# Layer-1 products of VectorE summed step by step in two chains

## The diff under test

VectorE no longer writes its 16 products of a group to slots. Each field's 128 x 128 block is multiplied out of PSUM by its x0 column and added to one of two running sums by one scalar_tensor_tensor; the first chain starts from the bias, the second with a multiply alone. The last step of each chain writes to a slot of `prods`. A step waits until the step two before it is done. `prods` holds 23 slots of ScalarE, two of the chains and one of the first sum: tensor_reduce sums 12 slots (before 21) and then 14 (before 20). The ring of `yd` counts steps instead of blocks.

```diff
--- before.py
+++ after.py
@@ -58,9 +58,11 @@
 NA0, ND0 = OWNERS[:HALF].count("A"), OWNERS[:HALF].count("D")
 YA, YD = 4, 2
 assert NA * GROUPS % YA == 0 and ND * GROUPS % YD == 0 and JB * BLOCKS >= F > JB * (BLOCKS - 1)
-S_BIAS = JB * HALF
-S_HALF = S_BIAS + 1
-S_SUM = S_HALF + F - JB * HALF
+CHAINS = 2
+STEPS = JB * ND
+S_HALF = JB * NA0
+S_CHAIN = F - STEPS
+S_SUM = S_CHAIN + CHAINS
 SLOTS = S_SUM + 1
 L0_TILES, L0_PRODS = 4, 2
 
@@ -78,7 +80,7 @@
 
 def slot_of(q):
 
-    return JB * q if q < HALF else S_HALF + JB * (q - HALF)
+    return JB * OWNERS[:q].count("A")
 
 
 def uses_before(i, ring, x):
@@ -125,6 +127,7 @@
         x1l = sb("x1l", [P, COLS], F32R)
         prods = sb("prods", [P, H, SLOTS])
         b1 = sb("b1", [P, H])
+        chain = sb("chain", [P, CHAINS, H])
         x2t = sb("x2t", [P, GROUPS, H])
         diag = sb("diag", [P, 2, GB, F1])
         gram = sb("gram", [P, F1, B])
@@ -138,6 +141,7 @@
 
         w0ab = gram[0:K0, 0:4, :].rearrange("p j b -> p (j b)")[:, 0:2 * T0 * H].rearrange("p (i n) -> p i n", i=2)
         after = prods[:, :, :].rearrange("p h s -> p (h s)")
+        assert SLOTS * H >= 2 * HID1 + HID1 // P * HID2
         wt1 = after[:, 0:2 * HID1].rearrange("p (i n) -> p i n", i=2)
         wt2 = after[:, 2 * HID1:2 * HID1 + HID1 // P * HID2].rearrange("p (i n) -> p i n", i=HID1 // P)
 
@@ -154,7 +158,7 @@
         bias_in, mlp0_in, mlp_in, out_done = sem("bias_in"), sem("mlp0_in"), sem("mlp_in"), sem("out_done")
         gathered = [sem(f"gathered{i}") for i in range(2)]
         tile_in = [sem(f"tile_in{i}") for i in range(L0_TILES)]
-        bias2d_ready, bias_laid = sem("bias2d_ready"), sem("bias_laid")
+        bias2d_ready = sem("bias2d_ready")
         w0_ready = sem("w0_ready")
         w1h_ready, w1_split = sem("w1h_ready"), sem("w1_split")
         rows_ready = sem("rows_ready")
@@ -344,7 +348,7 @@
                     wait_done(pe, ya_used, NA * n + k - YA + 1)
                 else:
                     out, ready = yd[(ND * g + k) % YD], yd_ready
-                    wait_done(pe, yd_used, ND * n + k - YD + 1)
+                    wait_done(pe, yd_used, JB * (ND * n + k - YD + 1))
                 fields = fields_of(q)
                 cols = slice(fields[0] * H, (fields[-1] + 1) * H)
                 xs, out = slice(g * P, (g + 1) * P), out[:, 0:len(fields) * H]
@@ -443,29 +447,36 @@
 
         @block.vector
         def _(dve):
-            def multiply(c, g, q):
-
-                n, k, fields = GROUPS * c + g, OWNERS[:q].count("D"), fields_of(q)
-                w, slot, at = len(fields), slot_of(q), g * F1 + fields[0]
+            def multiply_add(c, g, q):
+
+                n, k = GROUPS * c + g, OWNERS[:q].count("D")
                 dve.wait_ge(yd_ready, ND * n + k + 1)
-                if k in (0, ND0):
-
-                    wait_done(dve, sums_done, 2 * n + (1 if k else 0) - 1)
-                dve.tensor_tensor(prods[:, :, slot:slot + w].rearrange("p h j -> p j h"),
-                                  yd[(ND * g + k) % YD][:, 0:w * H].rearrange("p (j h) -> p j h", h=H),
-                                  turned(c)[:, at:at + w].rearrange("p (j o) -> p j o", o=1).to_broadcast([P, w, H]),
-                                  ALU.mult).then_inc(yd_used, 1)
+                for i, j in enumerate(fields_of(q)):
+                    step = JB * k + i
+                    wait_done(dve, yd_used, STEPS * n + step - CHAINS + 1)
+                    product = yd[(ND * g + k) % YD][:, i * H:(i + 1) * H]
+                    x = turned(c)[:, g * F1 + j:g * F1 + j + 1]
+                    run = chain[:, step % CHAINS, :]
+                    if step == STEPS - CHAINS:
+                        wait_done(dve, sums_done, 2 * n)
+                    out = run if step < STEPS - CHAINS else prods[:, :, S_CHAIN + step % CHAINS]
+                    if step == 1:
+                        dve.tensor_scalar(out, product, x, None, ALU.mult).then_inc(yd_used, 1)
+                    else:
+                        dve.scalar_tensor_tensor(out, product, x, run if step else b1[:, :],
+                                                 ALU.mult, ALU.add).then_inc(yd_used, 1)
 
             def sum_half(c, g, half):
 
                 n = GROUPS * c + g
                 dve.wait_ge(ya_used, NA * n + (NA if half else NA0))
-                dve.wait_ge(yd_used, ND * n + (ND if half else ND0))
                 if half:
+                    dve.wait_ge(yd_used, STEPS * (n + 1))
                     dve.wait_ge(sums_done, 2 * n + 1)
                     wait_done(dve, g_done, n - GROUPS + 1)
                     src, out = prods[:, :, S_HALF:SLOTS], x2t[:, g, :]
                 else:
+                    wait_done(dve, sums_done, 2 * n)
                     src, out = prods[:, :, 0:S_HALF], prods[:, :, S_SUM]
                 dve.tensor_reduce(out, src, AX.X, ALU.add).then_inc(sums_done, 1)
 
@@ -484,7 +495,7 @@
                     for half in range(2):
                         own = [q for q in range(half * HALF, (half + 1) * HALF) if OWNERS[q] == "D"]
                         for q in own:
-                            multiply(c, g, q)
+                            multiply_add(c, g, q)
                             if q != own[0]:
                                 continue
                             if nxt and (g, half) == (GROUPS - 1, 1):
@@ -512,8 +523,6 @@
             for i in range(T0):
                 multiply0(dve, 0, i)
             dve.wait_ge(bias_in, 3 * 16)
-            dve.tensor_copy(prods[:, :, S_BIAS], b1[:, :]).then_inc(bias_laid, 1)
-            dve.wait_ge(bias_laid, 1)
             split_x1(0, FRONT, x1h_front, x1_front)
             chunk(0, False, True)
             with dve.Fori(1, CHUNKS - 1) as c:
```

## The computation

```python
def _cin_layer(X0, Xi, W, b):              # X0 [512, 39, 16], W [128, 39 * Fi]
    Wr = W.reshape(H, F0_, Fi)
    return jnp.einsum('hjk,bjd,bkd->bhd', Wr, X0, Xi) + b[None, :, None]

e = jnp.stack([tbl_f[ids[:, f]] for f in range(39)], axis=1)
Xi, res = e, []
for W, b in ((W0, b0), (W1, b1), (W2, b2)):
    Xi = _cin_layer(e, Xi, W, b)
    res.append(Xi.sum(axis=2))
z = jnp.concatenate(res, axis=1)
h = jnp.concatenate([z, dense_ctx], axis=1)
h = jnp.maximum(h @ W_top1 + b_top1, 0.0)
h = jnp.maximum(h @ W_top2 + b_top2, 0.0)
y = h @ W_top3
```

## The kernel as it stood

| | before |
|---|---|
| median of 3 runs | 742.18 us |
| profiled execution | 741.41 us |
| its span | 739.6 us |
| TensorE busy | 679.3 us (92%) |
| VectorE busy | 641.2 us (87%) |
| ScalarE busy | 508.6 us (69%) |
| GpSimd busy | 365.8 us (49%) |

### One profiled run, no edit

One profiled execution on the slowest core, in us unless ns is written; L12 is line 12 of the kernel. 1 busy time (PEld: TensorE's weight loads), 2 busy tenths in 40 slices (PEclk: granted clock), 3 DMA queues, 4 the chain that ended last, 5 costly groups with the idle time before them and its releaser, 6 DMA issues.

```text
span 739.6 us, 12810 instructions
## 1 busy us (share of the span) xinstructions
PE 679.3 (92%) x2978; PEld 466.5 (63%) x2978; DVE 641.2 (87%) x444; ACT 508.6 (69%) x1629; POOL 365.8 (49%) x351
## 2 busy tenths in 40 slices
PE   0279999999999999999999999999999999888998
PEld 0147767667676767676767676676767666665443
DVE  0339999999999999999999999999999999999000
ACT  0227778777787878787877787777878787876002
POOL 6767774747464655656564747474643233000000
PEclk9999999999999999999999999999999999999999
DMA  6345322121222213030212121212222020000100
GB/s 202 95 118 189 98 48 81 47 81 47 67 60 65 63 34 94 8 103 20 93 35 81 47 80 47 81 47 68 60 68 58 31 77 3 2 15 2 57 0 1
DMA packets 28092, 45.71 MB, mean 62 GB/s; under 512 B 5968, under 2 KB 9424, under 8 KB 27817
## 3 DMA queue, kind: packets, MB, share of 16 engines
q1 hardware_dynamic: 20249, 39.06, 17.2%
q10 hardware_dynamic: 2704, 5.11, 2.8%
q0 software_dynamic: 5120, 1.32, 1.9%
HBM read 40.36 MB, written 5.11 MB: 61 GB/s over the span
## 4 chain that ended last, share of the span: by engine, by line
PE 58%; DVE 18%; issue 18%; DMA 2%; DVEq 1%; POOL 0%; ACT 0%; SPq 0%
PE acc L328 8%; DVE prods L454 8%; PE ya L351 7%; DVE x2t L470 6%; PE ya L352 6%; PE ya L353 6%; PE yd L351 6%; PE yd L353 5%; PE yd L352 5%; PE yd L419 5%; DVE prods L470 3%; PE misc L335 3%; PE misc L313 3%; DMA x_rows<-x 1%; DMA tiles<-x_rows 1%
## 5 line engine op out<-in xcount | busy, mean ns | idle before, releaser
L572 ACT ACTIVATE prods<-ya,x0t 128x128 f32<-128x128 f32 x1472 | 455.5, 495 | 138.4 <-PE ya L353 104.8
L454 DVE TENSOR_TENSOR prods<-yd,x0t 128x512 f32<-128x512 f32 x256 | 267.5, 1125 | 9.8 <-PE yd L353 9.8
L351 PE MATMUL ya<-w1h,x1h 128*128 128x512 f32 (+1 forms) x384 | 207.4, 540 | 0.0
L198 POOL TENSOR_TENSOR prod<-tiles,x0a 120x512 f32<-120x512 f32 x105 | 137.4, 1309 | 122.7 <-PE acc L328 115.7
L470 DVE TENSOR_REDUCE prods<-prods 128x128 f32<-128x2688 f32 x64 | 187.2, 2925 | 0.0
L258 POOL DMA_INDIRECT emb<-in_tables,rows x160 | 162.0, 1012 | 38.7 <-issue 30.3
L470 DVE TENSOR_REDUCE x2t<-prods 128x128 f32<-128x2560 f32 x64 | 178.5, 2789 | 0.1
L352 PE MATMUL ya<-w1l,x1h 128*128 128x512 f32 (+1 forms) x384 | 147.8, 385 | 0.0
L353 PE MATMUL ya<-w1h,x1l 128*128 128x512 f32 (+1 forms) x384 | 147.6, 384 | 0.0
L328 PE MATMUL acc<-prod,w 120*128 120x512 f32 x224 | 115.9, 602 | 9.7 <-DVE prod L198 9.7
L351 PE MATMUL yd<-w1h,x1h 128*128 128x512 f32 x256 | 106.5, 416 | 16.7 <-DVE prods L454 16.6
(11 more groups left out here) (66 smaller groups left out, 312.4 us busy)
## 6 DMA issues: line engine op xcount, KB each, us to landing
tiles<-x_rows SPq DMA_DIRECT2D x112, 240.0 KB, 3.2
w<-in_w SPq DMA_DIRECT2D x2, 2496.0 KB, 11.0
x_rows<-x ACTq DMA_DIRECT2D x16, 312.0 KB
x0a<-x_rows SPq DMA_DIRECT2D x48, 80.0 KB
emb<-in_tables,rows POOLq DMA_INDIRECT x160, 2.4
prods<-in_W_top SPq DMA_DIRECT2D x2, 512.0 KB, 4.1
gram<-in_w0ab SPq DMA_DIRECT2D x1, 840.0 KB, 6.5
x<-in_W_top SPq DMA_DIRECT2D x1, 256.0 KB, 2.5
```

The lines of the kernel that those rows point to most:

```text
L198: engine.tensor_tensor(prod0[:, i % L0_PRODS, :], tiles[:, slot, :], x0a[:, :], ALU.mult).then_inc(prod0_ready, 1)
L351: pe.matmul(out, x1h[:, xs], w1h[:, cols], start=True, stop=False)
L454: dve.tensor_tensor(prods[:, :, slot:slot + w].rearrange("p h j -> p j h"), yd[(ND * g + k) % YD][:, 0:w * H].rearrange("p (j h) -> p j h" ...
L572: mm = act.activation(prods[:, :, slot_of(q) + i], ya[(NA * g + k) % YA][:, i * H:(i + 1) * H], ACT.Copy, scale=turned(c)[:, g * F1 + j:g ...
```

## Timing with the edit

New time over old: 0.952, so faster.

The changed kernel took 706.08 us (median of 4 runs, 705.25 to 708.72) against 742.47 us (median of 4) for the kernel before, run beside it: ratio 0.952, 95% interval 0.950 to 0.955.

What follows compares the result with a forecast made beforehand. It took VectorE to bound the steady part, with gains ending at TensorE's floor: 17 us in some 13 chunks, about 3 and 7 in the last two, 0.8 at the end, 28 less 6 for waits, giving 720 us, range 710 to 735.

Steps and rivals of the forecast that it cites:

- VectorE bounds the kernel before: Steady part: VectorE busy for all of both 160 us stretches, while TensorE and ScalarE have slack.
- The sums lose 2.04 us a group: VectorE's two sums per 128 rows, cut to 12 and 14 slots: 1.22 and 0.82 us less, 2.04 us a group.
- A fused step of 128 elements costs 0.20 to 0.29 us: VectorE's sixteen multiply-and-add steps out of PSUM: 200 to 290 ns each, 3.2 to 4.6 us a group.
- break-even: Step cost at which VectorE's group gains nothing: (4.18 + 2.04) / 16 = 389 ns.
- Two chains hide a step's latency: VectorE's running sums: waiting for the step two before, at 287 ns latency plus a semaphore, should not slow the pitch.
- the slower side that the prediction named: VectorE steps at 430 ns, chain wait not hidden: 0.66 us more a group, kernel 784 us; chance of slower 0.09.
- TensorE alone needs 38.0 us a chunk: TensorE's own floor: matmuls 27.3, layer-0 6.0, gram 2.8 and layout work, 38.0 us against a 39.3 us chunk.
- a gram step: Part of TensorE's floor: four a chunk at about 0.7 us each, 2.8 us.
- The gain of a chunk: Some 13 chunks, limited by TensorE's floor: at most 1.3 us each, 17 us.
- Six us taken off for waits left in TensorE's stream: Deduction from the summed 28 us gain for waits that stay in TensorE's stream: 6 us.
- The last two chunks gain about 3 and 7 us: Last two chunks, lacking layout and then layer-0 matmuls, held by VectorE alone: about 3 and 7 us gained.
- The final sum gives 0.8 us more: End of the kernel: the shorter final sum adds 0.8 us to the gain.

## Looking back

### Why the direction was right and the size wrong

**The main cause.** VectorE set the pace before, and the change shortens its two sums of a group of 128 rows from 21 and 20 slots to 12 and 14, 2.93 and 2.79 us to 1.75 and 2.02. That alone is the gain: the kernel before with only its sums cut to those lengths (six and nine slots left out) took 703.25 us, and the changed kernel with its sums filled up to the old lengths with zeros took 783.49 us, against 741.15 for the kernel before beside them. TensorE is the bound after, in all chunks but the last: with sums over two slots each the changed kernel took 701.87 us, VectorE idled 62 of 160 us, and a steady chunk stayed at 37.31 us.

**VectorE bounds the kernel before: right.** It was busy for all of 160 us in each steady stretch, and shorter sums alone gained 38 us.

**The sums lose 2.04 us a group: right.** They lost 1.18 + 0.77 = 1.95 us. (By the prediction's own terms a group's largest gain is 3.0 us and not 3.1.)

**A fused step of 128 elements costs 0.20 to 0.29 us: right, at 0.264.** But the prediction set against it a multiply of 512 elements at 1.045 us, busy time over count; from start to start it is 0.955. Sixteen steps take 4.2 us from start to start in the best case against 3.8 for four multiplies, and with their waits 0.66 us a group more (from the kernel with filled-up sums: 41.9 us a chunk against 39.3). The true break-even with the shorter sums is about (3.82 + 1.95) / 16 = 0.36 us a step, not 0.389. This error did not reach the time of the steady chunks, since VectorE fell under TensorE's need all the same. In the last chunk it did: 38.2 us against 36.9 in the kernel with plain multiplies and shorter sums.

**Two chains hide a step's latency: right.** With a single running sum, where each step waits for the one just before it, the pitch was 0.47 us and the kernel took 866.16 us (one run); the slower side that the prediction named (0.43 us a step, 784 us) is what this change becomes without its second chain, and worse.

**TensorE alone needs 38.0 us a chunk: wrong, this is the term that was mis-sized.** It needs 37.3 us: a steady chunk took 37.31, and 37.31 again with nearly no sums. The terms for a layer-1 and a layer-0 step were right (0.23 and 0.86 us), but a gram step, the two matmuls on the finished `x2t`, was put at 0.7 us from a row of 0.74. In that row the step's weights had waited 0.36 us for VectorE's sum. TensorE's chain in the changed kernel, free of waits, has it at 0.54 (start, duration):

```profile
402.87 0.23 PE yd L357
403.10 0.54 PE misc L339 x2
403.64 0.23 PE ya L355
```

Four times 0.16 is 0.64 us a chunk, nearly all of the 0.7; turning x0 took 0.37 us where some 0.5 was put. The gain of a chunk is a small difference of large sums: 1.3 us was forecast and 2.0 came, 29.6 us in the fifteen chunk lengths, where the forecast had 17 in thirteen chunks and 3 in the next to last.

**Six us taken off for waits left in TensorE's stream: wrong.** There are none in the steady part: TensorE is busy for 160.00 of 160 us, and with VectorE still less loaded a steady chunk is no shorter. Waits do stay in the last chunk, 38.2 us against 34.7 with nearly no sums, but the 7 us forecast for that chunk already went by VectorE's pace.

**The last two chunks gain about 3 and 7 us: right.** The next to last took 35.8 us instead of 39.2, and the last, up to TensorE's closing work, 38.2 instead of 45.1.

**The final sum gives 0.8 us more: wrong.** Six sets of matmuls of the final layers stand ahead of the last gram step in TensorE's order and took 6.2 us in the kernel before; they start when TensorE is done with layer 1, so an earlier last sum is waited for by nobody. In the changed kernel the last sum ended at 645.43 us and the gram step started at 649.00; in the kernel before it was 684.44 and 684.61.

Altogether: without the 6 us taken off the same sum gives 714 us, and with 0.7 us more in 13 chunks, 705 us; 706.08 was measured. That this comes so near is in part luck: the final sum's 0.8 us is still in it, while 0.8 us gained before the first chunk and 4.6 us lost to the clock in the profiled execution are not.

### What to carry to other kernels

When work is taken off the bounding engine, the gain ends at the next engine's floor. Work that floor out from starts to starts in a stretch where the engine waits for nothing, and for every kind of instruction in it: here 0.16 us in one step, four times a chunk, comes to about 9 us over 14 chunks. Then take nothing more off for safety unless a row shows the wait. Work out the last chunk by itself: there TensorE had less to do and VectorE was still the bound.

Split a change into what it adds and what it removes. The fused multiply and add was the dearer half here (0.66 us a group more than plain wide multiplies); it paid because it let the sums shrink by 15 slots. A running sum of such short steps wanted two chains here: with one, each step waited for the one before it, and the gain was gone.

### What the runs showed of the hardware

A step of 128 elements out of PSUM that waits for the step before it has a pitch, from start to start, of 0.47 us; with two chains it is 0.264, and two steps of which neither waits for the other (the first of each chain, at 408.06 and 408.32 us in the changed kernel) stand 0.26 apart. So with two chains the instruction itself sets the pitch and not the wait.

A multiply of 512 elements out of PSUM with writes 164 bytes apart takes 0.955 us from start to start, 1.9 ns an element; the sums run at 1.06, by the difference of the two in the kernel before. The Trainium skill, "VectorE: DVE Perf Modes", in its section on the fixed extra latency of an instruction, has 120 cycles and the elements at 0.96 GHz for an operation out of PSUM, an estimate of 0.66 us here; the measured 0.955 differs. Whether the strided write, the broadcast operand or the PSUM source costs the difference was not tried.

TensorE's granted clock fell to its lower level for about 10 us in the closing work of the profiled execution of the changed kernel (0.54 and 0.50 of full in two windows of 5 us), after a stretch in which it was busy for 40.76 of 42 us. The six sets of closing matmuls took 7.9 us instead of 6.2, the last gram step with its copy 2.0 instead of 1.4, and the layer-2 matmuls 36.0 instead of 33.7: 4.6 us. The changed kernel with nearly no sums shows the fall too, in the same work: 0.85, 0.50 and 0.97 in the windows of 5 us from 640 to 655, after 40 us without a break. The kernel before with shorter sums, with that work at the same place, kept a granted clock of 1.00 after 39.39 busy us of 40. So the fall isn't a fixed price of the earlier arrival, and what brings it about stays open.
